# Distance loads of two pairs in one DMA, and a softplus step moved in VectorE's order

## What was changed

One DMA writes two neighbouring slots of the distance ring: each of 64 partitions gets one run of 8 KB from HBM in place of a run of 4 KB. ScalarE issues these at every even pair (two DMAs, one for each half of the partitions) in place of two at every pair, for pairs 10 and 11 ahead. Each pair of slots has one semaphore. The first two pairs of the first batch are still loaded one by one. In the general branch, VectorE's clamp and softplus stand ahead of chunk 1 instead of ahead of chunk 3.

```diff
-        dist_in = [sem(f"dist_in_{k}") for k in range(D_RING)]
+        dist_first = sem("dist_first")
+        dist_in = [sem(f"dist_in_{k}") for k in range(D_RING // 2)]
...
-            load_dist(0, 2)
-            load_dist(0, 3)
+            load_dist_of_two(2)
...
                     chunk(b, p, 0)
                     if p > 0:
                         add_up(b, odd, p - 1, 3)
+                    if not safe_z and (not last or p + 1 < PAIRS):
+
+                        clamp(b * PAIRS + p + 1, (p + 1) % 2)
+                        softplus(b * PAIRS + p + 1, (p + 1) % 2)
...
-                    if not safe_z:
-                        if not last or p + 1 < PAIRS:
-                            clamp(b * PAIRS + p + 1, (p + 1) % 2)
-                            softplus(b * PAIRS + p + 1, (p + 1) % 2)
...
         def _(act):
-            def load_dist(b, p):
-
-                t = 2 * (p % 2)
+            def load_dist_of_two(b, p):
+
                 for u in range(2):
-                    act.dma_start(dist_wide[u * M:(u + 1) * M, p % D_RING, :, :],
-                                  distances[b, p // 2, u, t:t + 2, :].partition_broadcast(M)).then_inc(dist_in[p % D_RING], 16)
+                    act.dma_start(dist_wide[u * M:(u + 1) * M, p:p + 2, :, :].rearrange("m p t e -> m (p t e)"),
+                                  distances[b, p // 2, u, :, :].rearrange("t e -> (t e)").partition_broadcast(M)
+                                  ).then_inc(dist_in[p // 2], 16)
...
-                act.wait_ge(dist_in[d], loads_of(b, p, 2, D_RING))
-                act.wait_ge(dist_in[d + 1], loads_of(b, p + 1, 2, D_RING))
-                nc.scalar.activation(sq[:, :, :, :], dist_wide[:, d:d + 2, :, :], ACT.Square,
+                act.wait_ge(dist_in[p // 2], 32 * (b + 1))
+                nc.scalar.activation(sq[:, :, :, :], dist_wide[:, p:p + 2, :, :], ACT.Square,
...
-                    if follows(p + 10):
+                    if p % 2 == 0 and follows(p + 10):
 
                         act.wait_ge(sq_done, by_two(b, p + 2))
-                        load_dist(b + (p + 10) // PAIRS, (p + 10) % PAIRS)
+                        load_dist_of_two(b + (p + 10) // PAIRS, (p + 10) % PAIRS)
```

More of the change, by code:

```diff
@@ L173, in slots_before, with squares_to @@
             return FIRST_SLOTS + SLOTS * b
-        def loads_of(b, p, copies, ring):
-            return 16 * copies * ((PAIRS // ring) * b + p // ring + 1)
+        def squares_to(b, p):
+            return 16 * ((PAIRS // RING) * b + p // RING + 1)
         def by_two(b, p):
@@ L190, in load, with load_dist, load_dist_of_two @@
                 sp.dma_start(adj_sb[:, buf, :], flat).then_inc(batch_in[buf], 16)
-            def load_dist(b, p):
-                t = 2 * (p % 2)
+            def load_dist(p, landed):
                 for u in range(2):
                     sp.dma_start(dist_wide[u * M:(u + 1) * M, p, :, :],
-                                 distances[b, p // 2, u, t:t + 2, :].partition_broadcast(M)).then_inc(dist_in[p], 16)
+                                 distances[0, 0, u, 2 * p:2 * p + 2, :].partition_broadcast(M)).then_inc(landed, 16)
+            def load_dist_of_two(p):
+                for u in range(2):
+                    sp.dma_start(dist_wide[u * M:(u + 1) * M, p:p + 2, :, :].rearrange("m p t e -> m (p t e)"),
+                                 distances[0, p // 2, u, :, :].rearrange("t e -> (t e)").partition_broadcast(M)
+                                 ).then_inc(dist_in[p // 2], 16)
             def store_squares(b):
@@ L229, in _ @@
             sp.sem_inc(out_written, OUT_CREDIT)
-            load_dist(0, 0)
+            load_dist(0, dist_first)
             load(0, 0)
             sp.dma_start(weights_sb[:, :], weights).then_inc(weights_in, 16)
-            load_dist(0, 1)
+            load_dist(1, dist_in[0])
             load(1, 1)
             store_squares(0)
-            load_dist(0, 2)
-            load_dist(0, 3)
+            load_dist_of_two(2)
             sp.wait_ge(squares_stored, STORES)
@@ L287, in factors @@
                 p = n // 2
-                pool.wait_ge(sq_in[p % RING], loads_of(b, p, 1, RING))
+                pool.wait_ge(sq_in[p % RING], squares_to(b, p))
                 pool.wait_ge(filt_taken, TAKEN_CREDIT - 2 * (R_RING - 1) + 2 * t)
@@ L491, in _, with first_square @@
         def _(act):
-            def load_dist(b, p):
-                t = 2 * (p % 2)
+            def load_dist_of_two(b, p):
                 for u in range(2):
-                    act.dma_start(dist_wide[u * M:(u + 1) * M, p % D_RING, :, :],
-                                  distances[b, p // 2, u, t:t + 2, :].partition_broadcast(M)).then_inc(dist_in[p % D_RING], 16)
-            def first_square(p):
-                act.wait_ge(dist_in[p], loads_of(0, p, 2, D_RING))
+                    act.dma_start(dist_wide[u * M:(u + 1) * M, p:p + 2, :, :].rearrange("m p t e -> m (p t e)"),
+                                  distances[b, p // 2, u, :, :].rearrange("t e -> (t e)").partition_broadcast(M)
+                                  ).then_inc(dist_in[p // 2], 16)
+            def first_square(p, landed):
+                act.wait_ge(landed, 32)
                 nc.scalar.activation(sq[:, p, :, :], dist_wide[:, p, :, :], ACT.Square,
@@ L508, in squares_of_two @@
             def squares_of_two(b, p):
-                d = p % D_RING
                 act.wait_ge(gauss_done, by_two(b, p) - 1)
-                act.wait_ge(dist_in[d], loads_of(b, p, 2, D_RING))
-                act.wait_ge(dist_in[d + 1], loads_of(b, p + 1, 2, D_RING))
-                nc.scalar.activation(sq[:, :, :, :], dist_wide[:, d:d + 2, :, :], ACT.Square,
+                act.wait_ge(dist_in[p // 2], 32 * (b + 1))
+                nc.scalar.activation(sq[:, :, :, :], dist_wide[:, p:p + 2, :, :], ACT.Square,
                                      bias=offs_col[:, 0:1]).then_inc(sq_done, 1)
@@ L574, in second_loads @@
                 squares_of_two(0, 2)
[L575 to L579, removed]
+                load_dist_of_two(0, 4)
+                load_dist_of_two(0, 6)
+                act.wait_ge(sq_done, 2)
+                load_dist_of_two(1, 0)
             nc.scalar.preload_act_table_set("natural_log_exp_and_others")
@@ L583, in _ @@
             act.wait_ge(weights_in, WEIGHTS)
-            for p in range(2):
-                first_square(p)
+            for p, landed in enumerate([dist_first, dist_in[0]]):
+                first_square(p, landed)
                 first_gaussians(p)
```

## The computation

```python
offsets = jnp.linspace(0.0, CUTOFF, NG)                    # NG = 64
g = jnp.exp(coeff * (e[:, :, :, None] - offsets) ** 2)
h = ssp(jnp.einsum('bijg,fg->bijf', g, W1) + b1)           # ssp = softplus - ln 2
Wf = jnp.einsum('bijf,gf->bijg', h, W2) + b2
rf = jnp.einsum('bjd,fd->bjf', r, Wa)
y = jnp.einsum('bjf,bijf->bif', rf, Wf * A * A)
y = ssp(jnp.einsum('bif,df->bid', y, Wd1) + bd1)
x = x + jnp.einsum('bid,ed->bie', y, Wd2) + bd2
```

## Where the time went without the edit

| what | value |
|---|---|
| time before, median of 3 runs | 2912.71 us (2903.95 to 2931.81) |
| the profiled execution's own time | 2921.78 us |
| its span in the trace | 2919.7 us |
| PE busy | 2865.9 us (98%) |
| ACT busy | 2849.2 us (98%) |
| DVE busy | 2705.0 us (93%) |
| POOL busy | 2517.1 us (86%) |
| moved by DMA | 822.99 MB, mean 282 GB/s |
| load of a pair's squares | 512 DMAs of 1024.0 KB, 15.5 us from issue to landing |
| load of half a pair's distances, from ACT's queue | 1016 DMAs of 256.0 KB, 8.8 us from issue to landing |

### Profiler output for the unedited kernel

The page is one execution under the profiler, slowest core; times in us unless marked ns, Lnnn a source line. Parts: engine busy times, 40 slices in busy tenths (PEclk is TensorE's granted clock), DMA queues, the critical chain, the costliest instruction groups (busy, mean ns, idle before and its releaser), DMA issues.

```text
span 2919.7 us, 56288 instructions
## 1 busy us (share of the span) xinstructions
PE 2865.9 (98%) x12873; PEld 1819.4 (62%) x12873; DVE 2705.0 (93%) x4624; ACT 2849.2 (98%) x1669; POOL 2517.1 (86%) x1348
## 2 busy tenths in 40 slices
PE   6999999999999999999999999999999999999998
PEld 3655666656666666666666666666666666666665
DVE  4988999989999999999999999999899999999998
ACT  7999999999999999999999999999999999999997
POOL 5878898888898898988888988989889889889887
PEclk8999999999999999999999999999999999999999
DMA  9999999999999999999999999999999999999993
GB/s 256 273 280 269 283 286 288 289 272 296 294 283 293 289 285 287 287 293 282 279 297 289 289 283 290 299 286 289 273 279 292 294 289 290 288 278 298 289 282 139
DMA packets 192677, 822.99 MB, mean 282 GB/s; under 512 B 28688, under 2 KB 61456, under 8 KB 127120
## 3 DMA queue, kind: packets, MB, share of 16 engines
q1 hardware_dynamic: 111376, 556.35, 61.4%
q10 hardware_dynamic: 81280, 266.40, 36.1%
HBM read 814.25 MB, written 8.39 MB: 282 GB/s over the span
## 4 chain that ended last, share of the span: by engine, by line
PE 39%; DMA 32%; POOL 15%; SPq 7%; issue 6%; DVE 1%; POOLq 0%; DVEq 0%; ACT 0%
DMA sq_wide<-squares 27%; PE filt_ps L622 16%; POOL factor L290 13%; PE z_ps L612 12%; PE filt_ps L616 10%; SPq L206 6%; DMA squares<-adj_sq 5%; DVE product L385 1%; POOL rstd L274 0%; POOL x_bd L263 0%; SPq L209 0%; PE filt_ps L630 0%; POOL xc L275 0%; POOL adj_sq L269 0%; DVE yt L393 0%
## 5 line engine op out<-in xcount | busy, mean ns | idle before, releaser
L290 POOL TENSOR_TENSOR factor<-sq_wide,rft 128x1024 f32<-128x1024 f32 x1024 | 2399.4, 2367 | 378.4 <-DMA sq_wide<-squares 313.6
L622 PE MATMUL filt_ps<-h,weights_sb 64*128 64x512 f32 x4096 | 1934.6, 602 | 0.1
L616 PE MATMUL filt_ps<-h,weights_sb 64*128 64x512 f32 x4096 | 1885.1, 595 | 30.1 <-DVE product L385 17.2
L385 DVE SCALAR_TENSOR_TENSOR product<-filt_ps,b_col,factor 128x512 f32<-128x512 f32 x2048 | 1521.0, 743 | 185.0 <-PE filt_ps L622 114.0
L393 DVE TENSOR_REDUCE yt<-product 128x4 f32<-128x512 f32 x2048 | 1382.5, 678 | 1.5 <-issue 1.5
L616 PEld LDWEIGHTS filt_ps<-h,weights_sb 64*128 64x128 f32 x4096 | 746.1, 187 | 572.8 <-issue 408.3
L612 PE MATMUL z_ps<-gauss,weights_sb 64*128 64x512 f32 x4096 | 1095.3, 600 | 1.9 <-ACT soft L525 1.9
L525 ACT ACTIVATE soft<-z_ps,weights_sb 128x2048 f32<-128x2048 f32 x512 | 1028.7, 2009 | 22.5 <-PE z_ps L612 22.0
L533 ACT ACTIVATE h<-soft 128x2048 f32<-128x2048 f32 x512 | 1000.1, 1953 | 9.6 <-PE filt_ps L622 9.6
L612 PEld LDWEIGHTS z_ps<-gauss,weights_sb 64*128 64x128 f32 x4096 | 559.2, 187 | 287.6 <-issue 77.6
L622 PEld LDWEIGHTS filt_ps<-h,weights_sb 64*128 64x128 f32 x4096 | 642.3, 185 | 116.7 <-PE filt_ps L616 0.9
(11 more groups left out here) (40 smaller groups left out, 338.6 us busy)
## 6 DMA issues: line engine op xcount, KB each, us to landing
sq_wide<-squares SPq DMA_DIRECT2D x512, 1024.0 KB, 15.5
dist_wide<-distances ACTq DMA_DIRECT2D x1016, 256.0 KB, 8.8
squares<-adj_sq SPq DMA_DIRECT2D x512, 8.0 KB
x_sb<-x_t SPq DMA_DIRECT2D x64, 64.0 KB, 9.3
adj_sb<-distances SPq DMA_DIRECT2D x64, 64.0 KB, 16.7
out_t<-out_sb SPq DMA_DIRECT2D x64, 64.0 KB, 16.5
dist_wide<-distances SPq DMA_DIRECT2D x8, 256.0 KB, 4.9
weights_sb<-weights SPq DMA_DIRECT2D x1, 545.5 KB, 6.1
```

The lines of the kernel that those rows point to most:

```text
L290: nc.gpsimd.tensor_tensor(factor[:, n % R_RING, :, :].rearrange("p u (c j) -> p u c j", c=GROUPS), sq_wide[:, p % RING, :, n % 2, :].rearr ...
L385: nc.vector.scalar_tensor_tensor(out=product[:, c, :], in0=filt_ps[:, c, :], scalar=b2_col[:, 0:1], in1=factor[:, n % R_RING, c % 2, :], o ...
L616: return nc.tensor.matmul(filt_ps[:, c, :], w2_sb[0:M, :], h[0:M, buf, c, :], start=True, stop=False).then_inc(half_done, 1)
L622: return nc.tensor.matmul(filt_ps[:, c, :], w2_sb[M:P, :], h[M:P, buf, c, :], start=False, stop=True).then_inc(filt_ready, 1)
```

## Timing with the edit

Change in run time: +4.6%.

The changed kernel takes 3056.16 us (median of 4 runs, 3041.25 to 3059.83) against 2917.85 us for the kernel before (4 runs, 2903.95 to 2931.81): 1.0464 times as long, 95% interval 1.04 to 1.0528. It is slower, where the prediction said 2884 us.

The account below looks back on a forecast made before the run. The prediction had ScalarE setting the pace, with the DMA engines just as full. From 2912.7 us it took off 31.6 us of ScalarE waits, giving 2881 us; counting nine tenths, it forecast 2884 us, range 2868 to 2906.

Parts of the forecast that it names:

- That path: Steady state: late squares make GpSimd wait (313.6 us), reaching ScalarE through VectorE and matmuls as 31.6 us idle.
- The step that failed: Distance loads: at q1's rate, q10 needs 29.4% of the span instead of 36.1%; engines' load falls from 97.5% to about 91%.
- The sum: Whole kernel: 2912.7 - 31.6 = 2881 us if every such wait goes; nine tenths taken, 2884 us.
- The step from a relieved DMA to the time: Steady state: slack in the DMA engines removes most of ScalarE's 31.6 us of idle time.
- The rival named in the prediction: Distance loads: doubled burst holds up squares, adding as much as it saves, near 2930 us; no chance of its own given.
- the moved softplus: General branch: does not run, since the logarithm writes h directly in all 512 pairs; no time assigned.

## Afterwards

### Why the prediction was wrong

**The main cause.** Writes into one half of the partitions (0 to 63, or 64 to 127) run at about half the rate of writes into all 128: in 2 us stretches with all 16 DMA engines full of distance packets of 8 KB, 230 GB/s in the changed kernel against 422 GB/s where one DMA filled all 128 partitions. The kernel before had the slow writes too, but sent 256 KB to one half, then 256 KB to the other; the change sends 512 KB to one half and then 512 KB to the other. The DMA engines were already 97.5% full, and the longer stretch into one half makes the loss: with 4 KB runs, two pairs requested at once and 512 KB for a half at a time the kernel took 3041.46 us, and with the same four DMAs in an order that turns to the other half after 256 KB it took 2904.46 us. With 8 KB runs the same remedy, DMAs of 32 partitions with the halves in turn, took the changed kernel from 3056.16 to 2921.1 us. Turning sooner gives back a part of the rate, not the double: where the distances had the engines almost alone, about 218 GB/s in the changed kernel and about 239 GB/s with the halves in turn.

The Trainium skill, page "SBUF — State Buffer", section "Door 1: The DMA port swizzle", states that partitions 0 to 63 reach 8 of the 16 ports through which DMA writes, no more than partitions 0 to 31, and gives 196 GB/s for 1 MiB into 64 partitions and 328 GB/s into 128. The traces agree on the near halving, at higher rates, 230 and 422 GB/s; the ports themselves are not visible in them.

**What bounds.** The prediction had ScalarE setting the pace, the DMA engines just as full, and late squares reaching ScalarE through GpSimd, VectorE and TensorE. That path was right, with the opposite sign: GpSimd's wait for the squares rose from 313.6 to 461.6 us, VectorE's wait for GpSimd from 55.5 to 201.3 us, and ScalarE's waits for TensorE and VectorE by 128.9 us, while the span grew by 138.3 us. TensorE also ran slower. After it had waited 4.9 us for VectorE, its granted clock was at the lower of its two levels, 1.2 GHz, for most of the stretch from 2388 to 2395 us (0.59 of full speed on average), and a matmul took 1.06 to 1.22 us in place of 0.59 us; over the whole execution the granted clock was 0.994 before and 0.983 after. How much of the span this costs was not measured by itself. It follows from the transfers and is not the cause: the order of the four DMAs alone moved it from 0.982 to 0.995.

**The step that failed.** The prediction put queue q10, which loads the distances in runs of 4 KB, at the rate of queue q1, which loads the squares in runs of 8 KB, once its runs are as long: 29.4% of the span instead of 36.1%. It took the difference in MB for one per cent of the span between the two queues (9.06 and 7.38) as a matter of packet length, and had no term for where the bytes land. But the queues differ in a second thing: the squares go to 128 partitions, the distances to 64. With all 128 partitions (and half of the distances left out), q10 needed 25.4% of a span of 2881.1 us with 4 KB runs and 23.4% of 2878.9 us with 8 KB runs: twice the length gains 2 points, all partitions gain 11. Into halves, with 512 KB for one at a time, length gained nothing: q10's packets took 1161 us with 4 KB runs and 1174 us with 8 KB runs. In the changed kernel q10 needed 38.4% of a longer span in place of the forecast 29.4%; its packet time rose from 1054 to 1174 us.

**The sum.** The step from a relieved DMA to the time was sound: where the loads went to all 128 partitions (with half of the distances left out), ScalarE's wait for `z` fell from 22.0 us to 3.2 us and the kernel took 2880.07 us, close to the 2881 us that the prediction's sum gave with every such wait gone. Only, the change did not relieve the DMA.

**The other side.** The rival named in the prediction, a doubled burst that delays the squares, 2930 us, had the sign but not the cause or the size: the burst by itself, with 4 KB runs and the halves in turn, took 2904.46 us. Nor do its words, as much added as was to be saved (28 us), lead to 2930 us: from 2912.7 us they lead to 2941 us.

**The softplus.** The prediction had the moved softplus not run. That was right: VectorE's instruction count is 4624 both times, and ScalarE's logarithm still writes `h` in all 512 pairs.

### What to carry to other kernels

When two DMA queues differ in rate, compare every respect in which their transfers differ; here the destination's partitions weighed more than the length of the runs. A load that fills the two halves of the partitions separately should change halves often, here after 256 KB and not after 512 KB, above all where another queue shares full engines. Merging DMAs is not free of risk when it lengthens the stretch into one half.

### What the runs showed of the hardware

Two DMAs into 64 partitions each are far from one DMA into 128: for the same bytes the distances took 36.1% of the DMA engines' span in the one form and 25.4% in the other, both with 4 KB runs, and the load of squares beside them landed after 15.5 and 5.2 us. The run with 128 partitions left out half of the distances; one DMA that brings the distances of both halves to all 128 partitions was not tried.

How much goes into one half in one stretch matters although every single stretch is into a half: 1161 us of packet time with 512 KB and 1080 us with 256 KB, all else equal, and about 214 and 246 GB/s where the distances had the engines almost alone. That engines which are a little ahead then already write into the other half, so that both halves take data at once, fits this and was not measured by itself.

Open is why 8 KB runs spread over two pairs, at 3093.98 us, took 38 us longer than the changed kernel that asks for both halves at once, although the packets of the distances took less time there (1107 us in place of 1174 us), and why 8 KB runs with the halves in turn (2921.1 us) did not reach the 4 KB runs with the halves in turn (2904.46 us).
